# A four-layer transformer kernel: another written-out order for its opening turns, and two waits moved

## What was changed

START holds the same 171 words in another order, so each engine does the same steps in a new sequence in the opening; TURN, WITH_L1 and TAIL are as they were. The fetch of gates waits for 8g + 16 (16 or 32) in place of 32 counts of the layer's own stores, and PE's wait for the identity matrix moves from the front of the list into step ZT, which is now PE's first step.

```diff
@@ -82,36 +82,36 @@
 """.split()
 
 START = """
-Z0.ZC Z0.ZT P0.ld P0.N P0.A Z0.ZL Z0.ZM Z0.ZA W0.raw P0.LN W0.cpb Z0.ZX P2.ld R0.ld P0.K W0.v P1.ld W0.self
-P1.N W0.v2 P0.K.d P0.Q P1.A P0.V P0.Q.d Z0.ZS0 Z1.ZL P0.V.d P1.LN Z1.ZA Z0.ZG P2.N P3.ld P1.Q Z0.ZS1 P2.A
-F0.S0 P1.K P1.Q.d
-F0.S1 W0.cp P1.K.d P1.V P5.ld Z2.ZA
-F0.S2 P2.LN W0.proj
-F0.S3 R0.C F0.X P1.V.d
-F1.S0 Z1.ZM F0.M R1.ld
-F0.T0 W0.fc1 Z2.ZS0 W0.cross P2.Q
-F1.S1 P2.K P2.Q.d P3.N F0.PV0
-F0.T1 Z1.ZC
-F1.S2 P2.K.d
-F1.S3 F1.X P0.RES P3.A P0.gld Z2.ZG
-F0.T2 Z1.ZX Z2.ZM F0.PV1
-F0.T3 F1.M Z2.ZS1 F0.O0 F0.O1 F0.PV2
-F1.T0 F0.PV3
-F1.T1 A0.PR
-F2.S0 F1.PV0 A0.PR.d Z3.ZA F1.PV1 F1.O0 Z2.ZL
-F1.T2 R0.KV R0.N
-F1.T3 Z2.ZC F1.PV2 Z3.ZL R0.A R0.KV.d R0.LN
-F2.S1 P1.RES R0.Q
-F2.S2 R0.Q.d P3.LN F1.PV3 Z3.ZM
-F2.S3 P2.V P1.gld W0.fc2 F1.O1 F2.X R0.RES
-G0.S0 A1.PR R2.ld P2.V.d Z3.ZS0 F2.M A1.PR.d
-G0.S1 R1.N P4.ld P2.RES Z3.ZG P3.Q
-F2.T0 P3.K G0.X P3.Q.d G0.M P2.gld R1.A R3.ld P3.K.d Z3.ZS1
-F2.T1 Z2.ZX F2.PV0 Z3.ZC R1.C
-G0.T0 F2.PV1 F2.O0 R1.LN Z3.ZX
-G0.T1 P4.N G0.O0 W1.l1 P4.A G0.O1 G0.PV0 R1.Q
-F2.T2 R1.Q.d G0.PV1
-F2.T3 R1.RES R1.KV F2.PV2 R1.KV.d
+W0.v Z0.ZT Z0.ZC P0.N P0.ld P0.A Z0.ZM Z0.ZX W0.cpb W0.proj Z0.ZL P0.LN Z0.ZA W0.raw Z1.ZL P2.ld W0.fc1 P0.Q
+P1.ld W0.self P0.Q.d Z1.ZA P0.K Z0.ZS0 P0.K.d Z1.ZC Z2.ZL Z2.ZA W0.cross P1.N Z0.ZG Z1.ZM Z1.ZX
+F0.S0 P1.A
+F0.S1 P0.V P0.V.d
+F0.S2 P1.LN Z0.ZS1 Z2.ZC
+F0.S3 Z2.ZG Z3.ZL Z2.ZS1 F0.X Z2.ZM Z2.ZX F0.M
+F0.T0 P2.N Z3.ZC R0.ld P1.Q Z3.ZA P1.Q.d F0.PV0
+F0.T1 P1.K Z2.ZS0
+F0.T2 P1.K.d Z3.ZM F0.PV1 P1.V
+F0.T3 P3.ld F0.PV2 F0.O0 Z3.ZG
+F1.S0 W0.fc2 R0.C P1.V.d
+F1.S1 P5.ld P2.A F0.PV3 W0.v2
+F1.S2 F0.O1
+F1.S3 P2.LN P0.RES P0.gld F1.X A0.PR A0.PR.d F1.M
+F1.T0 R0.N Z3.ZX R0.RES P2.Q P2.Q.d R1.ld
+F1.T1 P2.K R0.A P3.N R0.LN P2.K.d F1.PV0 P2.V F1.PV1
+F1.T2 Z3.ZS1 R0.Q P2.V.d
+F1.T3 F1.O0 R0.KV P3.A
+F2.S0 P1.RES W1.l1 F1.PV2 R2.ld R0.KV.d W0.cp
+F2.S1 R0.Q.d
+F2.S2 F1.PV3 F1.O1
+F2.S3 A1.PR F2.X P4.ld
+G0.S0 F2.M
+G0.S1 A1.PR.d P3.LN
+F2.T0 G0.X P1.gld R1.C P3.Q G0.M
+F2.T1 P3.K
+G0.T0 R1.N P3.Q.d P3.K.d R1.A F2.PV0 R1.LN F2.PV1 P4.N
+G0.T1 F2.O0 R1.Q G0.O0 G0.PV0
+F2.T2 Z3.ZS0 R1.Q.d G0.O1 P2.RES G0.PV1
+F2.T3 P4.A R1.KV R1.KV.d R1.RES R3.ld P2.gld F2.PV2
 """.split()
 TAIL = """
 P15.gld
@@ -749,7 +749,7 @@
                     x_biased[r].wait_before(sp, m, n, len(gate_now[r]))
                     gated_ready["A" if r == "P" else "E"].wait_before(sp, m, n, len(gate_now[r]))
                     g = 0 if r == "P" else 2
-                    sp.wait_ge(gate_stored, 32 * FULL_BEFORE[m] + 32)
+                    sp.wait_ge(gate_stored, 32 * FULL_BEFORE[m] + 8 * g + 16)
                     sp.dma_start(buffer(gate_now, r, m, n)[:, :, :],
                                  gate_rows[m][n:n + 1, g:g + 2, :].to_broadcast([P, 2, D]))\
                         .then_inc(gate_loaded[r].sem(m, n), 16)
@@ -1226,7 +1226,6 @@
             in_score = None
             in_acc = None
 
-            pe.wait_ge(ident_ready, 1)
             for (r, m, step, n, here), tiles in zip(steps, in_column_tiles(steps)):
                 if here is not None:
                     if in_ring[here] and step not in ("F20b", "F21b"):
@@ -1238,6 +1237,7 @@
                         drained(*in_score)
                     in_score = (r, m, step, n)
                 if step == "ZT":
+                    pe.wait_ge(ident_ready, 1)
                     pe.wait_ge(silu_step, 4)
                     for k in range(KC):
                         last = transpose(ps[:, k * nb:(k + 1) * nb], cond[:, k * P:(k + 1) * P], nb)
```

## The program it belongs to

```python
m = jax.nn.silu(mod) @ ada_w + ada_b
shift_msa, scale_msa, gate_msa, shift_mlp, scale_mlp, gate_mlp = [c[:, None, :] for c in jnp.split(m, 6, axis=-1)]
h = layer_norm(x)
h = h * (1.0 + scale_msa) + shift_msa
q, k, v = jnp.split(h @ qkv_w + qkv_b, 3, axis=-1)
x = x + (mha(q, k, v) @ self_o_w + self_o_b) * gate_msa
q = layer_norm(x, norm2_g, norm2_b) @ q_w + q_b
k, v = jnp.split(context @ kv_w + kv_b, 2, axis=-1)
x = x + mha(q, k, v) @ cross_o_w + cross_o_b
h = layer_norm(x)
h = h * (1.0 + scale_mlp) + shift_mlp
x = x + (jax.nn.gelu(h @ mlp_w1 + mlp_b1) @ mlp_w2 + mlp_b2) * gate_mlp
```

## Where the time went without the edit

| | |
|---|---|
| median of 3 | 2495.82 us (2494.53 to 2496.34) |
| the profiled execution | 2494.53 us, span 2492.7 us |
| PE busy | 2409.1 us, 97% |
| DVE busy | 1858.2 us, 75% |
| ACT busy | 1274.8 us, 51% |
| POOL busy | 469.7 us, 19% |
| chain that ended last | PE 80%, DVE 13%, issue 3%, ACT 2% |

### Profiler output for the unedited kernel

The page is one execution under the profiler, slowest core; times in us unless marked ns, Lnnn a source line. Parts: engine busy times, 40 slices in busy tenths (PEclk is TensorE's granted clock), DMA queues, the critical chain, the costliest instruction groups (busy, mean ns, idle before and its releaser), DMA issues.

```text
span 2492.7 us, 93701 instructions
## 1 busy us (share of the span) xinstructions
PE 2409.1 (97%) x41458; PEld 1595.5 (64%) x41458; DVE 1858.2 (75%) x3532; ACT 1274.8 (51%) x1810; POOL 469.7 (19%) x510
## 2 busy tenths in 40 slices
PE   6889999999999999999999999999999999999998
PEld 3556666666666666666666666666666666666665
DVE  6777777777777777777777777777677777776762
ACT  2444555555555555554554554555545445455443
POOL 0112211121111112211211211112122112122121
PEclk8999999999999999999999999999999999999999
DMA  6521322222222222222121221222232212212211
GB/s 204 169 75 65 103 79 83 86 79 85 88 74 79 81 93 73 87 98 71 62 84 69 80 77 59 80 92 73 87 110 84 85 63 84 85 63 85 89 35 39
DMA packets 143670, 209.28 MB, mean 84 GB/s; under 512 B 14978, under 2 KB 75588, under 8 KB 143268
## 3 DMA queue, kind: packets, MB, share of 16 engines
q1 hardware_dynamic: 143268, 203.30, 23.9%
HBM read 58.34 MB, written 4.39 MB: 25 GB/s over the span
## 4 chain that ended last, share of the span: by engine, by line
PE 80%; DVE 13%; issue 3%; ACT 2%; POOL 0%; DMA 0%; SPq 0%; DVEq 0%; POOLq 0%; ACTq 0%
PE ring L1222 35%; PE o_acc L1382 11%; PE score L1329 10%; PE ring L1218 9%; PE score L1351 8%; DVE row_max_F L1010 6%; DVE row_max_G L1010 5%; PE ring L1176 4%; PE score L1356 3%; ACT probs L1149 2%; DVE o_norm L1037 0%; DVE o_turned L1032 0%; PE ring L1258 0%; DMA room<-in_L_xcond_adaln_w_dram 0%; DVE v_self L984 0%
## 5 line engine op out<-in xcount | busy, mean ns | idle before, releaser
L1149 ACT ACTIVATE probs<-score 120x2048 f32<-120x2048 f32 (+1 forms) x320 | 601.9, 1881 | 389.3 <-PE score L1356 385.7
L1010 DVE TENSOR_REDUCE row_max_F<-score 128x8 f32<-128x2048 f32 x192 | 438.9, 2286 | 92.3 <-PE score L1329 90.0
L1010 DVE TENSOR_REDUCE row_max_G<-score 128x16 f32<-128x1920 f32 x128 | 276.2, 2158 | 110.9 <-PE score L1329 110.8
L1160 ACT ACTIVATE h_t<-ring,cols 128x256 f32<-128x256 f32 x384 | 161.1, 471 | 326.5 <-PE ring L1222 288.2
L1032 DVE STREAM_TRANSPOSE o_turned<-o_acc 128x512 f32<-128x512 f32 x224 | 160.1, 715 | 205.1 <-PE o_acc L1382 201.8
L1222 PE MATMUL ring<-w_fc,h_t 128*32 128x256 f32 x5184 | 306.6, 381 | 0.0
L1222 PE MATMUL ring<-x_t_E,w_fc 128*32 128x256 f32 x4640 | 273.4, 380 | 0.0
L1222 PEld LDWEIGHTS ring<-w_fc,h_t 128*32 128x32 f32 x5184 | 159.3, 110 | 105.4 <-issue 0.5
L1222 PEld LDWEIGHTS ring<-x_t_E,w_fc 128*32 128x32 f32 x4640 | 145.8, 110 | 98.7
L825 POOL TENSOR_TENSOR x<-x,gated 128x256 f32<-128x256 f32 x96 | 70.7, 737 | 701.6 <-DVE gated L1064 701.6
L1382 PE MATMUL o_acc<-probs,v_self 128*17 128x256 f32 x3072 | 202.1, 381 | 0.0
(11 more groups left out here) (150 smaller groups left out, 3999.2 us busy)
## 6 DMA issues: line engine op xcount, KB each, us to landing
k_F<-k_parts SPq DMA_DIRECT2D x192, 256.0 KB, 2.6
q_G<-q_parts SPq DMA_DIRECT2D x128, 256.0 KB, 2.7
k_G<-k_parts SPq DMA_DIRECT2D x256, 120.0 KB, 2.3
q_F<-q_parts SPq DMA_DIRECT2D x96, 256.0 KB, 2.4
gate_now_P<-gate_rows SPq DMA_DIRECT2D x48, 256.0 KB, 3.2
gate_now_E<-gate_rows SPq DMA_DIRECT2D x48, 256.0 KB, 3.5
x<-in_x_dram SPq DMA_DIRECT2D x16, 256.0 KB, 3.1
out_dram<-x SPq DMA_DIRECT2D x16, 256.0 KB, 3.4
```

Of the source, the lines that this page charges most:

```text
L1010: nc.vector.tensor_reduce(dst, src, AX.X, ALU.max).then_inc(row_max_ready[r].sem, 1)
L1149: nc.scalar.activation(probs[v % 2][0:keys, :, :], score[0:keys, :].rearrange("p (h q) -> p h q", h=2 * GROUPS), ACT.Exp, scale=SCALE).the ...
L1160: last = nc.scalar.activation(h_t[:, c, :], ps[:, c % 2 * NT:(c % 2 + 1) * NT], ACT.Gelu_apprx_tanh, bias=col(m, "fc1", c))
```

## On the chip

Change in run time: +0.98%.

The changed kernel takes 2521.59 us (median of 4, 2518.53 to 2523.17) against 2496.08 us (2494.53 to 2500.37): 1.0098 times as long, 95% interval 1.0081 to 1.0115, or 25.5 us slower. The forecast was slower, at 2506 us; the time lies above its range.

The account below looks back on a forecast made before the run. The prediction took latency to bound the opening, first the modulation load, then the one score buffer, with PE 97% busy afterwards. Its terms +9 + 6 - 5 gave about +10 us, so 2506 us, range 2492 to 2515.

Parts of the forecast that it names:

- F0.S0 starts 9 us late: Head of the opening: the first score unit starts near 34 us instead of 25.00 us, counted as +9 us.
- the chain that it named: Ahead of F0.S0: layer 1's load issued about 26 us, 4 to 5 us to land, 3 us of products and turning.
- The late first loads: Start of the opening: about 0.75 MB put ahead of the 1.57 MB modulation load costs about 3 us.
- This delay goes through to the end as it stands: From F0.S0 on: the 9 us late start enters the sum in full, as +9.
- The delay forecast as the largest term: Head of the opening: F0.S0 9 us later than 25.00 us, the +9 in the sum.
- The lost overlap of maxima and exponentials: Score units of the opening: the new order no longer hides the turn from maxima to exponentials, 2 x 3 us, +6.
- the filler moved forward: Opening: gives back perhaps 5 us of the 10.8 us that the units took over their least, -5.
- the unit chain at its least: Opening: 28 score units through one score buffer need at least about 86 us; they took 96.8 us before.
- The two changed waits: Gates fetch and PE's identity-matrix wait: worth nothing, since by then both counts are reached.

## Review

### Why the direction was right and the size wrong

The main cause of the 25.5 us is the new order of the score units, which leaves PE little to do while VectorE drains them. Before, in the middle of the opening, units drained by the row maximum (S, VectorE) and units drained by the exponential (T, ScalarE) of two neighbouring items came mostly in turn; the change makes them runs of four S and four T. That reordering alone, put into the kernel before with loads, projections and modulation kept in their order and places, cost 22.0 us (15 to 26 us by its interval). From the first score unit, F0.S0, to turn 3, the first turn behind the opening, all kernels do the same 28 units: with the old order of units they took 96.8 us, and 101.4 us behind the new head (the list up to F0.S0); with the new one 113.0 us, 120.6 us behind the old head, and 119.3 us where the units alone were reordered (there in the slowest of four executions). The handover is part of that: with the unit order alone changed, 6.7 us passed from F1.S3 to F1.T0, against 3.1 us between two S units.

In the changed kernel, DVE (VectorE) is busy 15.2 of 17.4 us in the run F1.S0..S3, so that PE gets little besides the score products and idles 6.5 us, its granted clock at 0.61; in the run of T units behind it PE is full for 15.5 of 15.8 us, while DVE has time to spare. The work that could fill PE's gaps stands in the run where PE has none. It is this, and not a run of S units as such, that goes with the loss: the kernel before has one of five (84.69 to 102.25 us) with other products between the units, and there PE was busy 15.55 of 17.56 us at a granted clock of 1.00. No run here put such work into the S runs of the changed kernel.

The prediction, step by step:

- *F0.S0 starts 9 us late.* Right: 11.2 us late in the two traces (36.19 against 25.00 us), by the chain that it named, and 9.0 and 9.2 us late against the two other traces with the old head (27.20 and 27.02 us). Layer 1's load went out at 27.85 and not at 25.27 us, and PE waited 5.28 us for it. The late first loads cost 2.2 us at the first modulation product, where 3 were forecast. The products of P0.Q and P0.K took 6.28 us and 3.69 us in the kernel before; but with the old head and only what stands behind it changed they took 6.54 and 6.66 us, so this difference is one between executions, and not the change's.
- *This delay goes through to the end as it stands.* Only in part. With the new head and the old order behind it the kernel lost 11.5 us. But with the old head and the new order it lost 24.3 of 25.5 us: layer 1's products, there behind F0.S1, and layer 2's, ahead of F0.M, hold the units up, and F0.T0 came at 53.7 us though F0.S0 was 9 us earlier. The delay forecast as the largest term is nearly covered by the rest of the change. Moving the modulation products back behind units gained 7.6 us up to F0.T0 and lost 10.3 us behind it (2523.2 us in all), partly by bias rows that this edit put ahead of F1.M.
- *The lost overlap of maxima and exponentials costs 2 x 3 us, and the filler moved forward gives 5 us back.* This is the step that failed. The exposed handovers were there (F0.S3 to F0.T0 7.0 us, F1.S3 to F1.T0 6.2 us, each some 3 to 4 us more than the 3.1 us of a unit), but no gain of the filler shows against them: from F0.S0 to turn 3 the kernel took 113.0 us against 96.8, so this term was +16.2 us and not about +1. The prediction counted the unit chain at its least and took the filler as free to fall into gaps; each engine walks its list in order, and the filler lay in the T runs, where PE was full.
- *The clock was not priced.* For the same work PE was busy 11.0 us longer up to turn 3, at a mean granted clock of 0.83 and not 0.92; 16.4 us more were idle. Of the 11.0 us, 2.6 are those of P0.Q and P0.K, which the change did not make. F0.S0's products took 1.23 us and not 0.74. The clock was 0.61 in the S run where PE was idle 6.5 of 17.4 us, and 1.00 in the T run that PE filled. The Trainium skill, page "TensorE: Matmul & The Clock Gate", section "HAM oscillation — how this bites in real kernels", tells of a kernel whose waits between groups of matmuls, there for loads, send TensorE back to its half rate of 1.2 GHz each time. The trace agrees, with waits for drains here. With useless products in PE's idle time between F0.S0 and F0.T0 the clock there rose from 0.78 to 0.92.
- *The two changed waits are worth nothing.* Nothing in the traces speaks against it, and the kernel with only the units reordered has neither and lost 22.0 us all the same; but no run changed them alone. Step ZT is PE's first step in the changed kernel, so the moved wait stands where it stood.

What stays open: how the 16.2 us behind F0.S0 would split between waits and half clock if only one could be taken away. In that stretch PE was busy 8.9 us longer and idle 7.3 us longer, but a slow product inside a wait costs nothing, and no run kept PE busy in its S runs. That the clock has a part is suggested by the kernel with only the units reordered: its fastest execution took 2510.45 us at a mean granted clock of 0.992, the one of the kernel before, and lost 13.8 us; its slowest took 2522.69 us at 0.987 and lost 26.0. The head's products P0.Q and P0.K took 6.28 us in a stretch where the granted clock reads 1.00; the run with useless products came to them later and took 6.53 us at a reading of 0.56, which suggests, and doesn't show, the half clock in both. Why they took 3.69 us in one execution and 6.54 in another behind the same list stays open too.

### What to carry to other kernels

Where one buffer is drained by two engines, look at the run of units whose drain is long and leaves PE free, and see that PE's other work stands in it. Taking the units of two items in turn does that, and hides the handover of one item behind a unit of the other; a run of S units with other products between them kept PE as busy in the kernel before. A bound from the chain of units alone is a least; before counting filler as free, check stretch by stretch which engine has time where the filler stands, and what clock TensorE is granted there. Compare more than one execution before a slow product is put down to a change: the same list gave 3.69 and 6.54 us for the same 16 products. And a delay at the front is worth only what is left of it at the next point that something else holds back.

### What the runs showed of the hardware

After 17 us in which PE was busy 16.66 us at a granted clock of 1.00 came 5.15 us in which it was busy 1.27 us, and the next 6.55 us of dense products ran at 0.56. In two S runs of the changed kernel, where every 3.1 to 4.0 us brings one burst of score products with little between, the clock was 0.61 and 0.76, and a burst of 16 products took up to 1.23 us and not 0.74; in a run of S units of the kernel before with PE busy 15.55 of 17.56 us it was 1.00. Behind the same list the same 16 products of 128x256 took 3.69 us in one execution and 6.54 in another, and both times the granted clock read 1.00 there.
